# Score maxima for 32 queries of 4 heads at a time, a stepped query stack, and attention results turned by VectorE

### What is the reference?

```python
# x: (16, 512, 256); 16 query heads, 4 key/value heads, head size 16
def attn(x):
    q, k, v = x @ Wq.T, x @ Wk.T, x @ Wv.T           # each key/value head serves 4 query heads
    scores = einsum('bhqd,bhkd->bhqk', q, k) / 4 + causal_mask
    return merge_heads(softmax(scores) @ v) @ Wo.T
def ffn(x):
    return x @ weight.T + x.reshape(..., 4, 64).sum(-2) @ disha
x = x + layernorm(attn(layernorm(x)))
x = x + layernorm(ffn(layernorm(x)))
```

### What does the change do?

`max_tile` takes as its 128 stationary columns 32 queries of all four heads of a key/value head, not 128 queries of one head. Block j (0 to 3) of a query tile then needs keys only up to 128 qt + 32(j+1). There are still 16 such products and 16 reductions for each unit. For this QS is laid out with the 32 queries outermost and (tile, i, block) innermost, so the stationary operand is read in steps of 8 columns in a part of one tile or 16 in a part of two, and the moving operand of `score_tile` in runs of 4 columns. The maxima come out in the order in which QS wants them: four DMAs of a unit carry them from `msplit`, partition by partition, into the rows of QS, and TensorE's turn and ScalarE's copy of them are gone. The results of `pv` are turned by VectorE in 32x32 blocks from PSUM (`turn_o`), divided, and turned back by VectorE (`turn_back`); ScalarE's copies and TensorE's transposes of them are gone. VectorE now does `ln2_apply` and `finish_out` of all units and ScalarE copies all of `x2T`. Sequence 0 begins with two parts of one tile each, where before all four parts had two tiles. All tables and bank numbers are new.

```diff
+PART_TILES = [(0, (0,)), (0, (1,)), (0, (2, 3)), (1, (0, 1)), (1, (2, 3))]
+FILLERS = 11
...
-    HEADS_OF = [4, 2, 1, 1]
-    MAX_TILES = [(u, TH * m + s) for u in range(UNITS) for s in range(0, TH, HEADS_OF[UNIT_AT[u][1]])
-                 for m in range(2)]
+    BLOCKS = {0: [(0, 1, 2, 3)], 1: [(0, 1), (2, 3)], 2: [(j,) for j in range(NB)], 3: [(j,) for j in range(NB)]}
+    MAX_ITEMS = [(u, r, i, js) for u in range(UNITS) for i in range(TG) for js in BLOCKS[UNIT_AT[u][1]] for r in range(2)]
...
-        QS = sb("QS", [P, B, TH, S], F32R)
+        QS = sb("QS", [P, B * NT * HG * TG * P], F32R)
...
+        def queries(tile):
+            j = PART_OF_TILE[tile]
+            at0 = TG * NB * (tile - NT * PART_TILES[j][0] - PART_TILES[j][1][0])
+            return QS[:, QS_AT[j]:QS_AT[j + 1]].rearrange("p (m c) -> p m c", m=P), at0
+
+        def by_column(a):
+            return a.rearrange("p (k c) -> p c k", k=QB)
+
+        def as_projected(a):
+            return a.rearrange("p (c k) -> p c k", k=QB)
...
             def stack_m(u):
-                sp.wait_ge(mT_ready, u + 1)
-                sp.dma_start(QS[MAX_ROW:P:MAX_STEP, b, :, P * qt:P * (qt + 1)].bitcast(F32),
-                             mT_sb[:, u, :]).then_inc(m_stacked[u], 16)
+                of_unit, at0 = queries(ROWS_OF[u])
+                w = TG * NB
+                sp.wait_ge(m_split, u + 1)
+                for n in range(2 * P // TILE):
+                    row = MAX_ROW + MAX_STEP * n
+                    sp.dma_start(of_unit[row:row + 1, :, at0:at0 + w].bitcast(F32),
+                                 msplit[:, u, w * n:w * (n + 1)]).then_inc(m_stacked[u], 16)
...
             def max_tile(n):
-                for i in range(k):
-                    s = h0 % TH + i
-                    last = nc.tensor.matmul(bank("max", n)[:, w * i:w * (i + 1)],
-                                            QS[row:row + TILE, b, s, P * qt:P * (qt + 1)],
-                                            KS[row:row + TILE, b, s % TG, 0:w], start=True, stop=True,
-                                            skip_group_check=True)
-                last.then_inc(max_in_psum, 1)
+                for k in range(len(MAX_ITEMS[items[0]][3])):
+                    for item in items:
+                        _, r, i, js = MAX_ITEMS[item]
+                        w = P * qt + QB * (js[k] + 1)
+                        last = nc.tensor.matmul(bank("max", item)[:, at0[item]:at0[item] + w],
+                                                of_unit[TILE * r:TILE * (r + 1), :, col0 + NB * i + js[k]],
+                                                KS[TILE * r:TILE * (r + 1), b, i, 0:w], start=True, stop=True,
+                                                skip_group_check=True)
...
-            def transpose_m(u):
...
             def score_tile(s):
-                                 QS[row:row + TILE, b, i:TH:TG, P * qt:P * (qt + 1)],
+                                 of_unit[TILE * r:TILE * (r + 1), :, col0 + NB * i:col0 + NB * (i + 1)],
...
-            def turn_o(u):
...
-            def turn_o_normed(u):
...
-            def copy_mT(u):
...
-            def copy_o(u):
...
-            def copy_oT(u):
...
+            def turn_o(u):
+                dve.wait_ge(pv_done, FIRST[u + 1] // KVH)
+                if u >= 2:
+                    dve.wait_ge(o_normed, u - 1)
+                nc.vector.transpose(o_turned[:, u % 2].rearrange("p (b h) r -> p h b r", h=HG),
+                                    bank("pv", u)[:].rearrange("p (h q b) -> p h b q", h=HG, b=NB)
+                                    ).then_inc(o_turned_done, 1)
...
             def norm_o(u):
+                nc.vector.tensor_tensor(o_sb[:, u % 2], o_turned[:, u % 2, :, 0:DH],
+                                        rz[:, u % 2, :].unsqueeze(2).broadcast_to([P, H, DH]),
                                         ALU.mult).then_inc(o_normed, 1)
+
+            def turn_back(u):
+                dve.wait_ge(o_normed, u + 1)
+                if u >= KEEP:
+                    dve.wait_ge(y_in_psum, u - KEEP + 1)
+                nc.vector.transpose(oT[:, u % KEEP].rearrange("p c (b q) -> p b c q", b=NB),
+                                    o_sb[:, u % 2].rearrange("p (b c h) d -> p b c (h d)", b=NB, c=NC)
+                                    ).then_inc(oT_ready, 1)
```

More of the change, by code:

```diff
@@ L66 @@
[L66 to L72, removed]
+    "triangles": {0: -994},
+    "zero_q": {0: -999},
+    "ln1_stats": {0: -998, 1: -997, 2: -993, 3: -987, 4: -985},
@@ new lines @@
+    "ln1_apply": {0: -996, 1: -995, 2: -990, 3: -989},
+    "low_q": {0: -991, 1: -984, 2: 201},
+    "low_k": {0: -992, 1: -983, 2: -982},
+    "sum_wf": {0: -988},
+    "wo_rows": {0: 2801},
+    "wf_rows": {0: -986},
+    "wf_columns": {0: 7601},
+    "turn_o": {0: 3001, 1: 4302, 2: 6101, 3: 7101, 4: 8701, 5: 8704, 6: 8710, 7: 8717},
+    "invert_z": {0: 3101, 1: 6102, 2: 7501, 3: 8301, 4: 8705, 5: 8708, 6: 8712, 7: 8718},
+    "norm_o": {0: 4001, 1: 6201, 2: 8001, 3: 8401, 4: 8706, 5: 8709, 6: 8713, 7: 8719},
@@ L87 @@
-    "finish_out": dict(enumerate([1500, 2500], 0)),
+    "ones_v": {0: -994},
+    "ln1_rstd": {0: -999, 1: -998, 2: -995, 3: -993, 4: -991},
+    "neg_mean": {0: -988, 1: 401, 2: 901, 3: 902, 4: 1401},
+    "ln1_apply": {4: -992, 5: -990, 6: -986, 7: -983},
+    "low_k": {3: 402, 4: 404},
+    "low_q": {3: 403, 4: 801},
+    "ones_k": {0: -996, 1: -985},
+    "zero_q": {4: -997, 5: -989, 6: -984, 7: 301},
+    "split_m": {0: -987, 1: -982, 2: 302, 3: 1101, 4: 1501, 5: 1801, 6: 2002, 7: 2301},
[3 rows of a table added]
@@ L133, in sandwich_kernel @@
     NEG = -3.0e38
+    QB = 32
+    NB = P // QB
+    NTB = S // QB
     TILE = 64
@@ L141, in sandwich_kernel @@
     MAX_ROW, MAX_STEP = len(Q_PART), TILE // 2
-    TH = H // 2
     TG = KVH // 2
     RING = 24
-    ZERO_STEPS = 4
-    ZERO_HEADS = TH // ZERO_STEPS
     KEEP = 4
-    LOAD_AT = [(b, t) for b in range(B) for t in range(NT)]
-    PART_AT = [(b, half) for b in range(B) for half in range(HALVES)]
     UNIT_AT = UNIT_ORDER
-    ROWS_OF = [LOAD_AT.index(unit) for unit in UNIT_AT]
-    PART_OF = [rows // 2 for rows in ROWS_OF]
+    ROWS_OF = [NT * b + qt for b, qt in UNIT_AT]
+    PARTS = len(PART_TILES)
+    PART_W = [P * len(tiles) for _, tiles in PART_TILES]
+    PART_OF_TILE = {NT * b + t: j for j, (b, tiles) in enumerate(PART_TILES) for t in tiles}
+    PART_OF = [PART_OF_TILE[rows] for rows in ROWS_OF]
     GROUPS = [0, 2, 1, 3]
@@ L159, in sandwich_kernel, with has, nth @@
     FIRST = [TILES.index((u, GROUPS[0], UNIT_AT[u][1])) for u in range(UNITS)] + [len(TILES)]
[L161 to L174 removed]
+    MASKED = [s for s, (u, g, kt) in enumerate(TILES) if kt == UNIT_AT[u][1]]
+    BLOCKS = {0: [(0, 1, 2, 3)], 1: [(0, 1), (2, 3)], 2: [(j,) for j in range(NB)], 3: [(j,) for j in range(NB)]}
+    MAX_ITEMS = [(u, r, i, js) for u in range(UNITS) for i in range(TG) for js in BLOCKS[UNIT_AT[u][1]] for r in range(2)]
+    MAX_STEPS = []
+    for n in range(0, len(MAX_ITEMS), 2):
+        MAX_STEPS += [(n, n + 1)] if len(MAX_ITEMS[n][3]) > 1 else [(n,), (n + 1,)]
+    MAX_DONE = [sum(len(js) for _, _, _, js in MAX_ITEMS[:n + 1]) for n in range(len(MAX_ITEMS))]
+    NEED = [sorted({PART_OF_TILE[NT * b + t] for t in range(qt + 1)}) for b, qt in UNIT_AT]
+    NEW_PARTS = [[j for j in NEED[u] if not any(j in NEED[v] for v in range(u))] for u in range(UNITS)]
+    PE_STEPS = ["max_tile", "pv", "transpose_x", "project_kv", "project_q", "turn_v", "wf_means",
+                "out_project", "turn_x2", "ffn"]
     def at(table, step, place):
         return [i for i, p in table.get(step, {}).items() if p == place]
+    def has(table, step, i):
+        return i in table.get(step, {})
+    def nth(table, step, i):
+        return sorted(table[step]).index(i) + 1
     def places(table, main):
@@ L293, in sandwich_kernel @@
         const_ready = sem("const_ready")
+        tri_ready = sem("tri_ready")
+        causal_ready = sem("causal_ready")
         k_ones_ready = [sem(f"k_ones_ready{b}") for b in range(B)]
         v_ones_ready = sem("v_ones_ready")
-        q_zeroed = [sem(f"q_zeroed{b}") for b in range(B)]
-        split_zeroed = sem("split_zeroed")
+        q_zeroed = [sem(f"q_zeroed{j}") for j in range(PARTS)]
         wfsum_ready = sem("wfsum_ready")
@@ L357, in load_x @@
+        QS_AT = [sum(PART_W[:j]) * HG * TG for j in range(PARTS + 1)]
         def load_x(queue, i):
-            b, t = LOAD_AT[i]
+            b, t = divmod(i, NT)
             queue.dma_start(x_sb[:, i, :], x_v[:, b, t, :]).then_inc(x_loaded[i], 16)
         def stack_k(queue, j, n):
-            b, t0 = PART_AT[j][0], PW * PART_AT[j][1]
-            queue.dma_start(KS[n:P:ROWS, b, :, t0:t0 + PW].bitcast(F32),
-                            k_split[:, j % SLOTS, K_PART[n], :].bitcast(F32)).then_inc(k_stacked[j], 16)
@@ new lines, in stack_k, with stack_q, zero_of @@
+            queue.dma_start(KS[n:P:ROWS, b, :, t0:t0 + PART_W[j]].bitcast(F32),
```

(161 more changed lines are left out.)

532 lines of the change are left out of this document (223 added, 309 removed), and 21 rows, old and new, of tables (ACT_AT, PE_AT, POOL_AT).

### What did one profiled run look like?

The page is one execution under the profiler, slowest core; times in us unless marked ns, Lnnn a source line. Parts: engine busy times, 40 slices in busy tenths (PEclk is TensorE's granted clock), DMA queues, the critical chain, the costliest instruction groups (busy, mean ns, idle before and its releaser), DMA issues.

```text
span 103.3 us, 2221 instructions; the slowest of 8 cores (103.0 to 103.3 us)
## 1 busy us (share of the span) xinstructions
PE 94.5 (91%) x595; PEld 55.7 (54%) x595; DVE 77.9 (75%) x328; ACT 77.1 (75%) x186; POOL 63.2 (61%) x133
## 2 busy tenths in 40 slices
PE   4989698997999999999999899999999999999910
PEld 1338477973745735663457433644453646688800
DVE  3367999999799999999998668987982220458571
ACT  3952435262958859999899899999998999688810
POOL 7765989992678379435883217510741849268870
PEclk9999999999999999999999999999999999999995
DMA  2978466343154800200000000000000110000232
GB/s 52 296 188 253 113 190 217 100 128 79 25 202 125 294 6 3 102 6 6 0 0 0 4 9 0 3 0 6 0 10 6 57 51 0 0 0 13 69 127 102
DMA packets 8219, 7.34 MB, mean 71 GB/s; under 512 B 784, under 2 KB 7952, under 8 KB 8208
## 3 DMA queue, kind: packets, MB, share of 16 engines
q1 hardware_dynamic: 7920, 6.95, 22.2%
q10 hardware_dynamic: 288, 0.26, 0.8%
HBM read 2.10 MB, written 1.05 MB: 30 GB/s over the span
## 4 chain that ended last, share of the span: by engine, by line
PE 61%; DMA 10%; ACT 8%; SPq 6%; issue 5%; POOL 3%; DVE 2%; POOLq 1%; ACTq 0%
PE ps_bank L632 16%; PE ps_bank L616 11%; PE ps_bank L598 9%; DMA dish_sb<-dish 6%; PE ps_bank L659 6%; PE ps_bank L677 4%; ACT PT L772 4%; ACT ln_squares L791 4%; PE ps_bank L641 4%; SPq L359 3%; DMA QS<-q_split 2%; DMA KS<-k_split 2%; PE ps_bank L649 2%; POOL ln_rstd L1033 2%; PE ps_bank L551 2%
## 5 line engine op out<-in xcount | busy, mean ns | idle before, releaser
L902 DVE CUSTOM_DVE_ANT_0 masked_scores<-ps_bank,causal 128x128 bf16<-128x128 f32 (+3 forms) x128 | 54.0, 486 | 4.3 <-PE ps_bank L598 4.2
L772 ACT ACTIVATE PT<-ps_bank 128x512 f32<-128x512 f32 x80 | 42.2, 606 | 2.2 <-PE ps_bank L616 1.7
L1102 POOL TENSOR_SCALAR_AFFINE_SELECT PT<-PT 128x512 f32<-128x512 f32 x32 | 19.6, 634 | 12.7 <-ACT PT L772 12.6
L598 PE MATMUL ps_bank<-KS,QS 64*128 64x128 f32 (+3 forms) x128 | 22.3, 353 | 1.0 <-DMA KS<-k_split 0.7
L616 PE MATMUL ps_bank<-QS,KS 64*128 64x512 f32 x80 | 20.8, 434 | 0.0
L632 PE MATMUL ps_bank<-PT,V 128*32 128x512 f32 x160 | 20.3, 601 | 0.1
L598 PEld LDWEIGHTS ps_bank<-KS,QS 64*128 64x128 f32 x128 | 13.3, 185 | 8.9 <-DVE m_raw L902 3.3
L616 PEld LDWEIGHTS ps_bank<-QS,KS 64*128 64x128 f32 x80 | 10.5, 184 | 6.0 <-DVE m_raw L902 1.9
L1033 POOL TENSOR_TENSOR ln_rstd<-ln_veps,powexp 128x1 f32<-128x1 f32 (+1 forms) x20 | 11.8, 590 | 1.7 <-POOL ln_veps L1039 0.2
L902 DVE DVE_READ_ACCUMULATOR2_ANT m_raw<- 128x1 f32 x128 | 10.6, 82 | 0.0
L911 DVE RECIPROCAL rz<-ps_bank 128x16 f32<-128x16 f32 x8 | 2.0, 255 | 9.5 <-PE ps_bank L641 9.5
(11 more groups left out here) (84 smaller groups left out, 129.1 us busy)
## 6 DMA issues: line engine op xcount, KB each, us to landing
QS<-q_split SPq DMA_DIRECT2D x9, 256.0 KB, 2.6
block_out<-xhat SPq DMA_DIRECT2D x8, 128.0 KB, 1.9
x_sb<-x SPq DMA_DIRECT2D x7, 128.0 KB, 5.0
KS<-k_split SPq DMA_DIRECT2D x12, 64.0 KB, 2.1
QS<-q_split SPq DMA_DIRECT2D x6, 128.0 KB, 2.2
wout_sb<-wout SPq DMA_DIRECT2D x1, 512.0 KB, 5.9
wqkv_sb<-wqkv SPq DMA_DIRECT2D x1, 256.0 KB, 3.3
x_sb<-x ACTq DMA_DIRECT2D x1, 128.0 KB, 2.9
```

The source lines that it names most:

```text
L598: last = nc.tensor.matmul(bank("max", n)[:, w * i:w * (i + 1)], QS[row:row + TILE, b, s, P * qt:P * (qt + 1)], KS[row:row + TILE, b, s % T ...
L772: nc.scalar.activation(PT[:, s % RING, :], bank("s", s)[:], ACT.Exp).then_inc(exp_done, 1)
L902: nc.vector.tensor_tensor_reduce(out=masked_scores[:, done % 3, 0:w], in0=bank("max", n)[:, w * i:w * (i + 1)], in1=causal[:, S - w:S], sc ...
L1102: nc.gpsimd.affine_select(out=v, in_=v, compare_op=ALU.is_ge, fill=0.0, base=0, pattern=[[0, HG], [1, P]], channel_multiplier=-1).then_inc ...
```

### How fast was the old version?

| what | before |
|---|---|
| time, median of 3 runs | 105.78 us (105.72 to 105.93) |
| span of the profiled execution, slowest core | 103.3 us |
| TensorE matmuls (PE) busy | 94.5 us, 91% |
| VectorE (DVE) busy | 77.9 us, 75% |
| ScalarE (ACT) busy | 77.1 us, 75% |
| GpSimd (POOL) busy | 63.2 us, 61% |
| share of the chain that ended last | PE 61%, DMA 10%, ACT 8%, SP queue 6%, issue 5% |
| mean granted clock, core 0 | 0.989 |

### What did the forecast say?

TensorE was taken to bound the kernel after the ramp. 8.5 us less work there, less 3 us for queueing and waits, plus 0.5 us from an earlier start, gave about 6 us off: 99.8 us, range 96.5 to 104.5 us.

### Faster or slower?

The kernel now needs 26.1% more time.

The changed kernel took 133.81 us (132.97 to 136.69) against 105.85 us in the same runs: a ratio of 1.261 (95% interval 1.253 to 1.269), so 28 us slower. I had forecast 99.8 us.

A forecast was written before the change was run, and what follows sets the result against it.

The forecast's parts named there:

- the sum: On TensorE's path: result transposes 5.3 us, turn of the maxima 0.9 us, narrower maxima products 2.3 us, together 8.5 us less.
- The strongest way to the other side: Stepped query-stack reads slow TensorE: 0.1 us on 80 score products, 0.05 us on 128 maxima, 14 us added; slower 0.15.
- expected 2.3 less: TensorE's 128 maxima products lose on average 48 of 256 columns, 0.018 us each, so 2.3 us less.
- the steps of the sum for single instructions: On VectorE: 128 reductions save 6.4 us, two turns a unit add 8.8 us, five more applications add 2.4 us.
- some 5: VectorE in all ends up some 5 us busier, mostly at the end, where it had room.
- The step from busy time to the end: From TensorE's 8.5 us less work to the kernel's time, after waits and an earlier start: about 6 us off.
- 3 us back for waits: 3 us off the gain for VectorE's queue behind the last maxima and waits the removed TensorE work used to cover.
- half a microsecond for an earlier start: In the ramp, a single-tile part brings the first maxima forward, four small DMAs take part back: 0.5 us net.

### Why was the prediction wrong?

**The main cause was not in the sum.** I had forecast 99.8 us, 6 us less than before. The step that failed first is a term that I had put at nothing: GpSimd's work. The change reorders the queries inside a tile of exponentials, and so GpSimd's causal mask walks its 512 elements with an inner loop of 4, where it was 128. Each of the 32 masks rose from 634 to 1584 ns. With this pattern alone in the old kernel, the time went from 105.0 to 133.4 us, which is as much as the whole measured loss (133.8 us). With the old pattern in the changed kernel it fell from 133.8 to 113.9 us. An inner loop of 32, also with three loops, gave 726 ns and 112.6 us, so the price comes to about 7.6 ns for each start of the inner loop, not to a third loop as such. I had added up only the engines that the change was about, TensorE and VectorE, and so took a GpSimd instruction with the same number of elements in the same memory to cost the same.

**Why 30 us on an engine with 40 us of idle time reached the end.** GpSimd was busy for only 63.2 of 103.3 us, but the idle time was not where the masks are: four must follow each other before a unit's first value product. Four took 2.5 us (4 x 634 ns) and now take 6.27 us. TensorE's own order is fixed, so it stands behind them, 10.7 us in all ahead of the value products, and its granted clock then falls from 1.00 to 0.50; the mean of the whole run was 0.875 on the slowest core, where it had been 0.989.

**The strongest way to the other side was the right worry in the wrong place.** I had feared that stepped reads of the query stack would slow TensorE, by 14 us on both operands together, and said that the time would then be about 109 us; that sum was wrong, as 105.8 + 14 - 8.5 is 111 us. The moving operand, read in runs of 16 bytes, showed no penalty: its shortest score product was 376 ns, against 383 ns before. The stationary one, in steps of 32 or 64 bytes, takes 287 ns at full clock for a load of 183 ns, and the products for the maxima kept TensorE busy for 30.2 us, where they had taken 22.3 and I expected 2.3 less. Reading it in a row brought them to 25.1 us, but only about 1.5 us off the kernel with the old mask, near the scatter between its runs. The Trainium skill, "SBUF — State Buffer", section "SBUF: two separate sides" (its note on cachelines), has it that reads which stay in one 16-byte line go at full bandwidth and each crossing to a new line is paid for. Both durations here agree with that.

**The forecast gain did not come even with the mask mended.** On VectorE the steps of the sum for single instructions held: reductions for the maxima 5.5 us less in all (forecast 6.4), turns at 0.708 and 0.433 us (forecast 0.7 and 0.4). VectorE as a whole grew by 8.2 us with the old mask, where I expected some 5. On TensorE the steps did not hold. I had expected 8.5 us less work there; with the old mask it was busy for 97.4 us, where it had been 94.5, because the products for the maxima took 7.9 us more and the scores and value products, partly at half clock, 3.3 us more, against the 10.3 us of the transposes. The step from busy time to the end failed too: I had taken the 8.5 us, put 3 us back for waits, added half a microsecond for an earlier start, and so had 6 us gained. The changed kernel with the old mask is 8.9 us slower than before.

Of these, 2.4 to 3.2 us go to the way of the maxima. Four small DMAs for each unit are issued one after another in about 2 us, and at 51.66 us it took 3.08 us more until they had landed; TensorE idled for 1.5 us and its clock fell. Letting the scores go without them gave 110.7 us, with the clock at 1.00 from 50 to 70 us on all eight cores. Some 1.5 us more, near the scatter between runs, are the stepped loads. These two were measured apart, not together, so 4 to 5 us stay open.

The ramp is a candidate for them. I had read 17.32 us as the start of the first maxima, but that was only where the chain of waits first met them: in the old kernel they started at 15.3 us, in the changed one at 16.1 us, so the single tiles brought nothing forward. The first score product starts at 30.0 us with the old mask, where it was 25.2 us. From 18 to 20 us TensorE is busy for only 0.23 us, behind VectorE's maxima, where it was busy for all of it before, and then works at half clock until about 25 us. As an estimate, 1.8 us of idle time and half of some 5 us at half clock are 4.4 of these 4.8 us; how much of it reached the end no run shows. With VectorE's weight work moved out of the ramp the stall and the half clock stayed, the first score product came hardly earlier (median of the cores 30.4 us, not 30.6), and the kernel became 3.2 us slower, since VectorE is the limit where that work then stood.

**The losses do not add up.** With the slow mask the old kernel took 133.4 us and the new one 133.8 us; with the fast mask they differ by 8.9 us. So with the slow mask nearly all that is better or worse elsewhere is hidden, which fits that the units then wait for the masks.

### What carries over to other kernels?

When a change reorders data inside a tile, price again every instruction that walks the tile, on every engine, and look at its inner loop and its steps, not only at its element count: here GpSimd's mask and TensorE's weight loads changed their price with the same elements. Where there is a choice, keep the inner loop long. Ask of an engine with idle time whether a consumer stands behind each of its instructions. And count a stall of TensorE with what may follow it: behind one of 1.5 us it ran for some 7 us at half clock. Whether the transposes that were taken out had kept it busy through such waits no run here shows.

### What did the runs show of the hardware?

- GpSimd's `affine_select` on 128 x 512 fp32 takes 634, 726 and 1582 ns with 4, 16 and 128 starts of its inner loop over the same memory.
- A TensorE weight load of 64 x 128 fp32r at full clock takes a median of 184 ns from columns in a row and 290 ns in steps of 8 or 16 columns (all eight cores, old kernel and changed kernel with the old mask). At half clock the two take about the same, 330 and 332 ns. A moving operand in runs of 4 columns shows no such price.
- VectorE's division of two SBUF operands took from 422 to 4107 ns in the changed kernel, and from 419 to 740 ns with the fast mask. This timeline of the changed kernel (start us, length us) has the longest:

```profile
51.65 1.58 POOL L1070 TENSOR_SCALAR_AFFINE_SELECT PT<-PT 128x512 f32<-128x512 f32 x1
...
52.73 4.11 DVE L876 TENSOR_TENSOR o_sb<-o_turned,rz 128x256 f32<-128x256 f32 x1
53.22 0.41 POOL L1021 TENSOR_SCALAR neg_mean<-ln_mv 128x2 f32<-128x2 f32 x2
53.59 3.12 POOL L1070 TENSOR_SCALAR_AFFINE_SELECT PT<-PT 128x512 f32<-128x512 f32 x2
```

GpSimd works without a gap from 51.65 to 56.71 us, and the division ends at 56.84 us, 0.13 us behind it. Over all eight cores, the 24 divisions of the changed kernel with no mask beside them took 419 to 426 ns, the 40 with one 426 to 4115 ns. The old kernel's divisions, whose first input came from PSUM, took 423 to 426 ns, all 64 of them, though half had a mask beside them. The Trainium skill, "SBUF — State Buffer", section "Who interferes with whom", says that a VectorE instruction with both inputs in SBUF contends with GpSimd's reads, and that whoever is second waits until the first is done. These rows agree with the contention; but a division that takes 0.42 us alone and ends 0.13 us after the mask must have done part of its work before. What it cost the kernel no run here shows.
- ScalarE's and VectorE's writes of the split queries in steps of 16 columns took about 1.04 us for 512 elements, where plain ones took 593 and 678 ns.
